# Graph network edge sum: zeros for bucket ends and spare tiles written by the sync engine instead of GpSimd

**Trace summary.** The page is one execution under the profiler, slowest core; times in us unless marked ns, Lnnn a source line. Parts: engine busy times, 40 slices in busy tenths (PEclk is TensorE's granted clock), DMA queues, the critical chain, the costliest instruction groups (busy, mean ns, idle before and its releaser), DMA issues.

```text
span 1756.9 us, 60480 instructions
## 1 busy us (share of the span) xinstructions
PE 1671.6 (95%) x14853; PEld 1584.3 (90%) x14853; DVE 1324.5 (75%) x3881; ACT 1073.1 (61%) x3479; POOL 1172.5 (67%) x1482
## 2 busy tenths in 40 slices
PE   7887899999999999999999999999899999999995
PEld 4687899999999999999999999999799999999953
DVE  7874676767677777777777777777489989898857
ACT  1444455555555555555555555555488888888876
POOL 1565677777777777777777777777655555555536
PEclk9898999999999999999999999999899999999998
DMA  6388778777777777767766667777699999999922
GB/s 161 114 278 280 245 250 261 263 253 244 244 245 228 223 225 225 222 214 222 221 216 211 217 219 223 228 225 225 191 294 298 300 301 301 304 301 302 297 65 71
DMA packets 166151, 413.21 MB, mean 235 GB/s; under 512 B 28533, under 2 KB 43813, under 8 KB 163896
## 3 DMA queue, kind: packets, MB, share of 16 engines
q1 hardware_dynamic: 103824, 234.69, 43.1%
q0 software_dynamic: 54608, 174.58, 30.3%
q10 hardware_dynamic: 7689, 3.60, 1.1%
HBM read 234.52 MB, written 178.23 MB: 235 GB/s over the span
## 4 chain that ended last, share of the span: by engine, by line
PE 75%; DMA 10%; issue 4%; ACT 3%; POOL 3%; DVE 1%; POOLq 1%; ACTq 0%; SPq 0%; DVEq 0%
PE ps L1229 45%; PE ps L1301 23%; DMA buckets<-arena,index 6%; DMA arena<-in_feats 4%; PE ps L1187 2%; PE ps L1200 2%; PE ps L1240 1%; POOL buckets L522 1%; DMA buckets<-arena,direct_at 1%; ACT arena L1084 1%; PE ps L1191 1%; ACT arena L1086 1%; ACT arena L1014 1%; ACT reach L969 0%; POOL xn L594 0%
## 5 line engine op out<-in xcount | busy, mean ns | idle before, releaser
L1229 PE MATMUL ps<-arena 128*120 128x129 f32 x9084 | 1053.7, 275 | 2.2 <-DVE arena L803 2.1
L1229 PEld LDWEIGHTS ps<-arena 128*120 128x120 f32 x9084 | 1028.4, 184 | 4.6 <-DVE arena L803 2.5
L522 POOL DMA_INDIRECT buckets<-arena,index x757 | 783.9, 1035 | 261.2 <-issue 154.7
L803 DVE TENSOR_SCALAR arena<-slot_no,slot_f 128x360 f32<-128x360 f16 x1514 | 555.5, 419 | 258.6 <-PE ps L1229 228.1
L1014 ACT ACTIVATE arena<-ps 120x387 f32<-120x387 f32 x757 | 372.9, 493 | 367.3 <-PE ps L1229 290.7
L1301 PE MATMUL ps<-mark,members 128*128 128x128 f32 x3648 | 412.6, 276 | 8.7 <-ACT mark L1115 7.1
L1301 PEld LDWEIGHTS ps<-mark,members 128*128 128x128 f32 x3648 | 410.7, 193 | 10.6 <-issue 10.0
L847 DVE TENSOR_SCALAR mark<-node_no,members 128x128 f32<-128x128 f16 x1368 | 361.9, 331 | 56.4 <-DMA members<-buckets 47.7
L564 POOL TENSOR_TENSOR sums<-sums,staged 128x128 f32 x456 | 224.9, 493 | 198.7 <-ACT staged L1103 109.2
L969 ACT ACTIVATE reach<-block_no,arena 128x128 f16<-128x128 f16 x806 | 316.1, 393 | 0.7 <-PE ps L1240 0.7
L1109 ACT ACTIVATE apart<-node_no,members 128x128 f32<-128x128 f16 x456 | 181.2, 397 | 33.3 <-DMA members<-buckets 24.5
(11 more groups left out here) (169 smaller groups left out, 626.3 us busy)
## 6 DMA issues: line engine op xcount, KB each, us to landing
members<-buckets SPq DMA_DIRECT2D x456, 258.0 KB, 3.6
arena<-in_feats SPq DMA_DIRECT2D x201, 516.0 KB, 4.7
buckets<-arena,index POOLq DMA_INDIRECT x757
xn<-in_x ACTq DMA_DIRECT2D x1, 2800.0 KB
arena<-in_xT SPq DMA_DIRECT2D x11, 250.0 KB, 4.1
out_rows<-xn SPq DMA_DIRECT2D x11, 224.0 KB
buckets<-arena,direct_at POOLq DMA_INDIRECT x98, 2.3
arena<-in_src SPq DMA_DIRECT2D x1, 805.5 KB
```

The source lines that it names most:

```text
L522: pool.indirect_dma_start(units, bass.IndirectOffsetOnAxis(ap=index[0:SLOTS, s, b:b + 1], axis=0), rows[0:SLOTS, o, :], None).then_inc(sca ...
L803: dve.tensor_scalar(perm[0:TP, b, t, :], slot_no[0:TP, :, :].rearrange("p r b -> p (r b)"), slot_f[0:TP, s, b * TPB + t:b * TPB + t + 1], ...
L1229: mm = pe.matmul(ps[0:SLOTS, MOVED + b, r * ROWF:(r + 1) * ROWF], perm[0:TP, b, t, r * SLOTS:(r + 1) * SLOTS], feat[0:TP, s, b * TPB + t, ...
```

**Starting point.**

| | before |
|---|---|
| time, median of 3 runs | 1762.06 us (1759.19 to 1765.44) |
| the profiled execution's own time | 1758.64 us |
| its span | 1756.9 us |
| PE busy | 1671.6 us (95%) |
| DVE busy | 1324.5 us (75%) |
| ACT busy | 1073.1 us (61%) |
| POOL busy | 1172.5 us (67%) |
| DMA moved | 413.21 MB, 235 GB/s |
| granted TensorE clock, mean | 0.978 |

**Task.**

```python
edge_aggr = zeros((6250, 128)).at[row].add(edge_features)     # row is src
combined = concatenate([x, edge_aggr, global_expand], -1) @ W_c + b_c
h = softplus(combined @ W1 + b1)
h = softplus(h @ W2 + b2)
out = layernorm(x + h @ W3 + b3)
```

**Patch.** GpSimd's `fill` and ScalarE's `take_fill` go away. VectorE computes the first rows of all zero writes on one partition, and the sync engine loads each row number into a register and writes the zeros with an ordinary DMA. The stretch behind a bucket's end is cut in pieces of 256, 128, 64, 32 and 16 rows by the bits of its length; a piece whose bit isn't set goes to a junk area. In each body i from 2 to 49 the sync engine writes the pieces of 256 and 128 rows behind the first reload, one spare tile of 512 rows behind the second, and the three small pieces behind the third: 1008 rows of 516 bytes. The pieces of the last bucket are written once before the loop. Before the loop GpSimd makes eight more small constant rows (iotas) than before. Some declarations, the semaphores and VectorE's arithmetic for the rows are left out below.

```diff
@@ -68,15 +68,13 @@
     SPARES = -(-(MOST - SURE) // SPT)
 
     PIECE = 4 * QR
-    PIECES = TROWS // PIECE
-    AT_ONCE = P // PIECES
-    ENDS = -(-KS // AT_ONCE)
-    FILLS = SPARES + ENDS
+    SIZES = 5
+    WRITES = SPT * SPARES
     END_GAP = GAP - 1 + PIECE
-    assert FILLS <= BODIES and PIECES % 32 == 0
+    assert PIECE << SIZES == TROWS and WRITES == K - 1 and BODIES - 2 == WRITES
     FAR = (SPT * SPARES + 1) * TROWS
     JUNK = (MOST + 2) * TROWS + FAR + STREAMS * SPARE
-    DROWS = JUNK + P * PIECE
+    DROWS = JUNK + K * (TROWS - PIECE)
     UNIT = 3
     RUNITS = ROWF // UNIT
     assert STEPS - MOST <= END_GAP // QR and SPT * QR * ROWF <= KS * P
...
@@ -118,9 +116,9 @@
         part_row = sb("part_row", [P, 1])
         gap_rows = sb("gap_rows", [P, 1])
         far_rows = sb("far_rows", [P, 1])
-        back_no = sb("back_no", [P, 1])
-        junk_no = sb("junk_no", [P, 1])
-        spare_no = sb("spare_no", [P, SPARES])
+        junk_no = sb("junk_no", [P, SIZES, K])
+        spare_no = sb("spare_no", [P, WRITES])
+        size_no = sb("size_no", [P, SIZES, K])
         ones32 = sb("ones32", [P, P])
         differ = sb("differ", [P, P])
         before16 = sb("before16", [P, P], f16)
...
@@ -400,9 +401,26 @@
 
             for s in range(XS):
                 reload(1, s)
+            def zero(row, rows, done):
+                at_ = sp.value_load(row, min_val=0, max_val=DROWS - rows)
+                sp.dma_start(buckets[bass.ds(at_, rows), :].rearrange("(p r) f -> p (r f)", r=8),
+                             zero_src[0:rows // 8, 0:8 * ROWF]).then_inc(done, 16)
+
+            def zero_end(k, sizes):
+                for j in sizes:
+                    zero(end_rows[0:1, j, bass.ds(k, 1)], PIECE << j, ends_zeroed[j])
+
+            sp.wait_ge(zero_rows_made, 2)
+            zero_end(K - 1, range(SIZES))
             with sp.Fori(2, BODIES) as i:
                 for s in range(XS):
                     reload(i, s)
+                    if s == 0:
+                        zero_end(i - 2, (4, 3))
+                    if s == 1:
+                        zero(spare_rows[0:1, bass.ds(i - 2, 1)], TROWS, spares_zeroed)
+                    if s == 2:
+                        zero_end(i - 2, (2, 1, 0))
 
             for c in range(BODIES * XS, CHUNKS):
                 sp.wait_ge(moved, packed(0, (c + 1 - XS) * CB))
...
@@ -417,7 +435,9 @@
             for o in range(STREAMS):
                 sp.wait_ge(scattered[o], (len(range(o, NBAT, STREAMS)) - (DIRECTS if o == STREAMS - 1 else 0)) * 16 + 16)
             sp.wait_ge(direct_landed, DIRECTS * 16 * TPB)
-            sp.wait_ge(filled, 16 * FILLS)
+            for zeroed in ends_zeroed:
+                sp.wait_ge(zeroed, 16 * K)
+            sp.wait_ge(spares_zeroed, 16 * WRITES)
 
             def load_members(s, m):
                 sp.dma_start(members[:, m, :],
...
@@ -473,9 +493,10 @@
             for t, pattern, base, mult in (
                     (block_no[:, :], [[1, P]], 0, 0), (slot_no[:, :, :], [[1, ROWS], [ROWS, SLOTS]], 1, 0),
                     (node_no[:, :], [[1, P]], 1, 0), (tile_no[:, :], [[1, STEPS]], 0, 0),
-                    (part_row[:, :], [[0, 1]], 0, ROWS * RUNITS), (back_no[:, :], [[0, 1]], -PIECE, -PIECE),
-                    (junk_no[:, :], [[0, 1]], JUNK, PIECE),
-                    (spare_no[:, :], [[SPT * TROWS, SPARES]], 0, SPT * QR)):
+                    (part_row[:, :], [[0, 1]], 0, ROWS * RUNITS),
+                    (spare_no[:, :], [[TROWS, WRITES]], 0, 0),
+                    *((junk_no[:, j, :], [[TROWS - PIECE, K]], JUNK + PIECE * ((1 << j) - 1), 0) for j in range(SIZES)),
+                    *((size_no[:, j, :], [[0, K]], 2 * PIECE << j, 0) for j in range(SIZES))):
                 pool.iota(t, pattern, base=base, channel_multiplier=mult,
                           allow_small_or_imprecise_dtypes=True).then_inc(iota_set, 1)
 
...
@@ -498,15 +519,6 @@
                     zero_src[0:K, 0:(GAP if o < STREAMS - 1 else END_GAP) * ROWF], None).then_inc(scattered[o], 16)
             pool.wait_ge(last_zeroed, 16)
 
-
-            def fill(i, n):
-
-                pool.wait_ge(fill_taken, i + 1)
-                if not isinstance(i, int):
-                    pool.nop(nofuse=True)
-                pool.indirect_dma_start(
-                    units, bass.IndirectOffsetOnAxis(ap=fill_now[:, :], axis=0),
-                    zero_src[:, 0:n * ROWF], None).then_inc(filled, 16)
 
             def scatter(i, k):
 
...
@@ -540,14 +552,7 @@
                 scatter_direct(i)
 
             scatter_body(0)
-            fill(0, SPT * QR)
-            with pool.Fori(1, SPARES) as i:
-                scatter_body(i)
-                fill(i, SPT * QR)
-            with pool.Fori(SPARES, FILLS) as i:
-                scatter_body(i)
-                fill(i, PIECE)
-            with pool.Fori(FILLS, DIRECTS) as i:
+            with pool.Fori(1, DIRECTS) as i:
                 scatter_body(i)
             for g in range(DIRECTS * BODY, NBAT):
                 scatter(0, g)
...
@@ -1012,13 +1021,6 @@
                 elif not isinstance(i, int) or turn:
                     act.wait_ge(scattered[o], turn * 16 + 16)
                 act.activation(rows[0:SLOTS, o, :], ps[0:SLOTS, MOVED + k % CB, 0:BLK], ACT.Copy).then_inc(rows_ready, 1)
-
-            def take_fill(i):
-
-                wait(act, filled, i * 16)
-                if not isinstance(i, int):
-                    act.nop(nofuse=True)
-                act.activation(fill_now[:, :], fill_at[:, bass.ds(i, 1)], ACT.Copy).then_inc(fill_taken, 1)
 
             act.wait_ge(local_a, 2)
             for c in range(XS - 2):
...
@@ -1042,14 +1044,7 @@
 
             for k in range(BODY):
                 take(0, k)
-            act.wait_ge(fill_at_made, 1 + AT_ONCE)
-            take_fill(0)
-            with act.Fori(1, FILLS) as i:
-                for k in range(BODY):
-                    take(i, k)
-                    if k == 2 * CB:
-                        take_fill(i)
-            with act.Fori(FILLS, BODIES - 1) as i:
+            with act.Fori(1, BODIES - 1) as i:
                 for k in range(BODY):
                     take(i, k)
             for g in range((BODIES - 1) * BODY, NBAT):
```

More of the change, by code:

```diff
@@ L169, in gnn_bucketed_edge_sum_mlp_layernorm @@
         tile_ends = sb("tile_ends", [P, 2, KS])
-        end_f = sb("end_f", [P, 2, ENDS * AT_ONCE])
-        fill_at = sb("fill_at", [P, FILLS])
-        fill_now = sb("fill_now", [P, 1], i32)
+        lack_i = sb("lack_i", [P, SIZES + 1, K], i32)
+        lack = sb("lack", [P, SIZES + 1, K])
+        piece_set = sb("piece_set", [P, SIZES, K])
+        piece_row = sb("piece_row", [P, SIZES, K])
+        last_start = sb("last_start", [P, K])
+        end_rows = sb("end_rows", [1, SIZES, K], i32)
+        spare_rows = sb("spare_rows", [1, WRITES], i32)
         window = sb("window", [1, STEPS], i32)
@@ L275, in gnn_bucketed_edge_sum_mlp_layernorm @@
         ends_copied = sem("ends_copied")
[L276 to L279, removed]
+        lack_made = sem("lack_made")
+        pieces_made = sem("pieces_made")
+        zero_rows_made = sem("zero_rows_made")
+        ends_zeroed = [sem(f"ends_zeroed{j}") for j in range(SIZES)]
+        spares_zeroed = sem("spares_zeroed")
         last_zeroed = sem("last_zeroed")
-        fill_taken = sem("fill_taken")
-        filled = sem("filled")
         feats_loaded = [sem(f"feats_loaded{s}") for s in range(XS)]
@@ L725, in _ @@
                                      ALU.add, ALU.subtract).then_inc(places_a, 1)
-            dve.wait_ge(iota_set, 9)
+            dve.wait_ge(iota_set, 7)
             dve.wait_ge(places_a, 1)
@@ L763, in zero_writes @@
             def zero_writes():
+                dve.wait_ge(iota_set, 17)
                 dve.wait_ge(ends_copied, 1)
[L768 to L787, removed]
+                tile_end, rows_end = tile_ends[0:1, 0, 0:K], tile_ends[0:1, 1, 0:K]
@@ new lines, in zero_writes @@
+                dve.tensor_scalar(spare_rows[:, :], spare_no[0:1, :], tile_ends[0:1, 0, K - 1:K], None, ALU.add)                   .then_inc(zero_rows_made, 1)
+                dve.scalar_tensor_tensor(lack_i[0:1, 0, :], tile_end, float(-GAP), rows_end, ALU.add, ALU.subtract)                   .then_inc(lack_made, 1)
+                dve.wait_ge(lack_made, 1)
+                for j in range(SIZES, -1, -1):
+                    dve.tensor_single_scalar(lack_i[0:1, j, :], lack_i[0:1, 0, :], 4 + j, ALU.logical_shift_right)                       .then_inc(lack_made, 1)
@@ new lines, in zero_writes @@
+                dve.wait_ge(lack_made, 2 + SIZES)
+                dve.tensor_copy(lack[0:1, :, :], lack_i[0:1, :, :]).then_inc(lack_made, 1)
+                dve.wait_ge(lack_made, 3 + SIZES)
+                dve.scalar_tensor_tensor(piece_set[0:1, :, :], lack[0:1, 1:SIZES + 1, :], -2.0, lack[0:1, 0:SIZES, :],
```

(15 more changed lines are left out.)

**Estimate beforehand.** The prediction took TensorE to bound the undisturbed scatter stage. From 1762 us it took off 43 for the bodies with zero writes and added 10 for new traffic and 1 for the start: 1730 us, range 1712 to 1756.

**Outcome.** New time over old: 0.9764, so faster.

| | before | after |
|---|---|---|
| time, median of 3 runs | 1762.06 us | 1720.10 us (1720.02 to 1723.66) |
| ratio to before | | 0.9764 (0.9743 to 0.9784) |
| span of the profiled execution | 1756.9 us | 1718.3 us |
| first direct scatter to the last | 89.4 to 1232.0, 1142.6 us | 91.0 to 1194.5, 1103.5 us |

The kernel is 42 us faster. The spans differ by 38.6 us, and all of it lies in the loop: 1142.6 - 1103.5 = 39.1 us. The loop starts 1.6 us later.

A forecast was written before the change was run, and what follows sets the result against it.

The forecast's parts named there:

- The excess of the bodies with writes: Scatter loop: bodies with zero writes take 25.6 us against 22.9, 43 us in all, nearly all of which goes away.
- GpSimd's issue was on no limiting path: Scatter loop: GpSimd's 17 us of issue limit nothing.
- TensorE bounds an undisturbed body: Scatter stage: a body without a zero write behind it takes 22.9 us, bounded by TensorE.
- the price went by bytes: Loop, strongest way to slower: 0.53 MB costs 0.9 us a body wherever it stands; 1786 us; chance of slower 0.08.
- the place behind the reload matters: Sync engine's zero writes stand behind the reload following the direct scatter, so the load ScalarE lacks is not behind them.
- The new traffic: Loop: spread zero writes cost 0 to 0.5 us in each of 48 bodies, say 0.2, 10 us.
- The sync engine's register loads: Loop, slower case: they delay reloads by half a microsecond that TensorE feels, making 1.4 us a body, 67 us.
- the slower forecast: Whole kernel: price by bytes plus register loads, 1762 - 43 + 67 = 1786 us; chance of slower 0.08.
- The later start: Before the loop: some added iotas on GpSimd cost under 2 us, entered as 1 us.
- the start of the sum: Whole kernel before the change: 1762 us, from which the forecast's terms are taken.

**Why the forecast was right in size, and wrong in half of the cause.**

**The main cause.** The kernel is 42 us faster (1762.1 to 1720.1 us) because 17 of the loop's bodies lost two surcharges. All 17 were 1.2 us longer, 20 us in all, because GpSimd, already full with 17 indirect DMAs, had to issue an 18th: thirteen bodies took 24.1 us instead of 22.9 for this alone. Four took 30.0 us, some 24 us more in all, because a 3.2 MB write held up the feature reload: 12.9 us to landing instead of 4.3, so that ScalarE waited up to 8.6 us and TensorE up to 5.1, and TensorE's granted clock averaged 0.90 there. With all zero writes put behind the loop, every body took 22.9 us; after the change it takes 23.0. With only the four big writes cut into 24 of 0.53 MB, the bodies of 30.0 us were gone, but 20 more had an 18th DMA, and the kernel took 1768.9 us, 5 us longer.

**The excess of the bodies with writes, forecast as 43 us: right.** Summed body by body it is 44 us. The forecast read its size off the trace and put all of it down to bytes that delay a feature load, which holds for 24 of the 44 us. That the whole excess went away even so is in part luck: the change took away both causes at once, the second without the forecast counting it.

**That GpSimd's issue was on no limiting path: wrong.** This is the step that failed. It counted 17 issues as 17 us of a 22.9 us body. Between two of its indirect DMAs GpSimd shows 0.3 us idle even when it waits for nothing, so one takes 1.34 us of it, and 17 fill 22.8 us of a 22.9 us body. In the stretch of the 1.06 MB writes its idle time is 66.8 us ahead of 216 DMAs, 0.31 us each, so next to none of it is a wait. With one 66 KB indirect DMA added to each body of the kernel after, the time rose by 58 us to 1778.4 us, 1.2 us a body; a 0.95 us memset in its place cost 33 us; a memset of 130 elements could not be seen. The same zeros by GpSimd, evenly 0.53 MB behind every body, took 1799.1 us, slower than before. Spreading alone lost 37 us; taking the writes from GpSimd is what let them be spread. The duration of such an instruction doesn't tell of its transfer: 0.96 to 1.12 us were shown for 3.2 MB and 0.98 us for 66 KB. The Trainium skill (Perfetto Trace Analysis, DMA Instruction — SWDGE (GPSIMD)) says that the profile's end for it is when the descriptors are made and not when the data has moved. The trace agrees: with the zero writes alone behind the loop the instruction took 0.96 to 0.98 us, and the data had landed 4.6 us after the issue in the median and 9.5 us at most.

**That TensorE bounds an undisturbed body: not the whole of it.** GpSimd bounds it too, or nearly: 0.95 us more of GpSimd's time lengthened the body by 0.7 us, 0.24 us more did not visibly. TensorE counts as busy for 680 of 685 us of the calm stretch, so it is close to its own limit as well. Which of the two would be the shorter alone no run shows.

**That the price went by bytes, 0.9 us for 0.53 MB as the way to a slower kernel: wrong where it was applied.** Bytes were nearly free up to a point: 0.52 MB more in each of 48 bodies, behind the reload, cost 5 us in the median and 12 in the slowest run, 0.1 to 0.24 us a body. Beyond it they were dear: 1.56 MB more in each of 16 bodies cost 76 us. The four big writes of before belonged to the second kind; the 13 others cost GpSimd's time and not their bytes.

**That the place behind the reload matters: right, and shown.** The same 0.52 MB in front of the reload that ScalarE lacks took 1759.5 us, 39 us more than without it, against 5 us behind it. It alone was not the gain: GpSimd's writes in mid-body gave only 6 us.

**The new traffic, forecast at 10 us, cost 4:** the loop is 1103.5 us long against 1099.3 with no zero writes in it. **The sync engine's register loads,** which the slower forecast charged half a microsecond a body, cost at most a part of these 4 us at six writes a body; with eighteen a body, at 1.1 to 1.4 us each, the time was 1845.9 us. **The later start was 1.6 us,** forecast as under 2. Of the 10 us between the forecast 1730 and the measured 1720 the cheaper new traffic explains 6; 3 more are the start of the sum, the median of 1762.1 us, where the profiled execution that the other terms come from took 1758.6 us. From there, 1758.6 - 44 + 4 + 2 = 1721 us.

Left open: a GpSimd zero write of 0.53 MB in every body costs 1.5 us and one of 1.06 MB 1.2 us. The difference lies in GpSimd's scatters, 1.055 us in the mean against 1.029 us; why they take longer no run shows.

**What to carry to other kernels.**

Add up an engine's instructions together with the fixed gaps between them, over one turn of the loop, before calling it free: at 77% busy in the loop GpSimd was full, and one more DMA a turn cost 1.2 us whatever it moved. Plain writes whose addresses fit a register can go to an engine with idle issue time, behind the load that the loop waits for and not in front of it. A transfer that is cheap in small shares can be dear as a burst, so find out separately what a body can carry.

**What the runs showed of the hardware that was not expected.**

- GpSimd's indirect DMAs started 1.27 us apart at best, 1.34 to 1.36 us in the mean, and hardly depended on size (66 KB to 3.2 MB: 0.96 to 1.12 us and the 0.3 us gap).
- Dynamic writes of the sync engine with the row number loaded from SBUF came every 1.1 to 1.4 us (6 in 6.5 us, 9 in 12.8 us).
- With the DMA engines 85% busy over the loop the kernel lost 5 us in the median; with 86% on average in a stretch of bursts, the bodies took 27.5 us instead of 23.0. The mean share of the DMA engines did not tell these two apart, ScalarE's longest wait for a load did (4.3 and 11.0 us).
